# Attention of layer 1: units of four heads by 256 queries, and maxima shared between ScalarE and VectorE

## The edit

A unit is now four heads by 256 queries, so there are eight units of eight steps, and a step has one exponential of 128 x 1024. Scores keep their two pairs of PSUM banks, used by alternate steps. Eight maximum jobs make a unit's maxima; a job is one head and one tile of 128 queries against both halves of the keys. Twelve jobs stand ahead of the first step and one goes into each step after it, until all 64 are done. A plain job is two reductions as before. An assisted job (the first twelve, then two of every eight) multiplies the queries with the difference of the key halves, ScalarE copies that through Relu into SBUF, and one VectorE instruction adds it to the scores of the first half and takes the largest. The first nine of the early jobs also use idle score banks. Spreads of the first two quads are copied by ScalarE, those of the last two by VectorE. The dummy products are gone. Four buffers of probabilities replace three.

```diff
+UNITS1 = 2 * QUADS
+HALF1 = CHUNK // 2
+AHEAD1 = 4
+PROBS1_RING = 4
 SMALL_BANKS = 3
...
+MAX_JOBS = 8
+OTHERS = 3
+PE_FIRST = 0
+TAKE_AT = 0
+SPREAD_BY_VECTOR = 2
+def by_vector(y):
+    x, c = y
+    if x[0] == "max":
+        return not (assisted(x) and c == 1)
+    return x[0] != "shift" and x[1] >= SPREAD_BY_VECTOR
+def max_job(m):
+    v, r = divmod(m, MAX_JOBS)
+    k, at = divmod(r, 4)
+    return ("max", v, (2, 0, 3, 1)[at], k)
+def spread_jobs(g):
+    return [("xq", g), ("xk", g, 0), ("xk", g, 1)]
+def assisted(x):
+    _, v, j, k = x
+    m = MAX_JOBS * v + 4 * k + (2, 0, 3, 1).index(j)
+    return m < MAX_JOBS + AHEAD1 or (j, k) in ASSISTED1
+ASSISTED1 = ((2, 0), (2, 1))
+class Fills1:
+    def __init__(self):
+        tops = [[(max_job(m), c) for c in (1, 0)] for m in range(UNITS1 * MAX_JOBS)]
+        first = MAX_JOBS + AHEAD1
+        self.before = [(x, 0) for x in spread_jobs(0)]
+        for m in range(first):
+            self.before += tops[m]
+            if m == MAX_JOBS:
+                self.before += [(x, 0) for x in spread_jobs(1) + [("shift", 0)]]
+        self.steps = []
+        for t in range(UNITS1 * STEPS1):
+            v, u = divmod(t, STEPS1)
+            parts = list(tops[t + first]) if t + first < len(tops) else []
+            g = v // 2 + 2
+            if v % 2 == 0 and g < QUADS and u % 2 == 1 and u < 6:
+                parts.append((spread_jobs(g)[u // 2], 0))
+            if u == STEPS1 - 3 and v + 1 < UNITS1:
+                parts.append((("shift", v + 1), 0))
+            self.steps.append(parts)
+        self.order = self.before + [y for parts in self.steps for y in parts]
+        self.number = {y: n for n, y in enumerate(self.order)}
+        self.of_read = {y: n for n, y in enumerate(y for y in self.order if by_vector(y))}
+        self.others = [y[0] for y in self.order if y[0][0] == "max" and y not in self.of_read]
+        self.copies_before = [y for y in self.before if y not in self.of_read]
+        self.copies = [[y for y in parts if y not in self.of_read and y[0][0] != "shift"] for parts in self.steps]
+        for t, parts in enumerate(self.steps):
+            for y in parts:
+                if y[0][0] == "shift":
+                    self.copies[t + 1].insert(0, y)
+        self.of_copy = {y: n for n, y in enumerate(self.copies_before + [y for parts in self.copies for y in parts])}
+        self.bank, self.previous, last, rolled = {}, {}, {}, 0
+        for y in self.order:
+            x, c = y
+            m = None if x[0] != "max" else tops.index([(x, 1), (x, 0)])
+            if m is not None and m <= MAX_JOBS and m % 3 < 2:
+                bank = SMALL_BANKS + 2 * (m % 3) + c
+            else:
+                bank = rolled % SMALL_BANKS
+                rolled += 1
+            self.bank[y] = bank
+            self.previous[y] = last.get(bank)
+            last[bank] = y
...
+        probs = [sb(f"probs1_{v}", [P, 4, HALF1], F32) for v in range(PROBS1_RING)]
         context = [sb(f"context{g}", [P, CHUNK], F32) for g in range(QUADS)]
-        maxima = [sb(f"quad_maxima{v}", [P, 4, QUERY_TILES, OWN_CHUNKS], F32) for v in range(2)]
-        top = sb("quad_top", [P, 4, QUERY_TILES], F32)
-        minus_max = sb("quad_minus_max", [P, QUERY_TILES, P], F16)
+        maxima = sb("unit_maxima", [P, UNITS1, 4, 2, OWN_CHUNKS], F32)
+        top = sb("unit_top", [P, 4, 2], F32)
+        larger = [sb(f"larger{v}", [P, CHUNK], BF16) for v in range(2)]
+        others = [sb(f"others{v}", [P, CHUNK], F32) for v in range(OTHERS)]
+        minus_max = sb("unit_minus_max", [P, 2, P], F16)
...
+            def top_scores(y):
+                x, c = y
+                _, v, j, k = x
+                g, half = divmod(v, 2)
+                q0 = half * HALF1 + k * P
+                free(fills.previous[y])
+                if half == 0 and k == 0:
+                    taken(pe, (("xk", g, 1), 0))
+                keys = xk[g][ROWS1[j], c * CHUNK:(c + 1) * CHUNK]
+                if c == 1 and assisted(x):
+                    pe.wait_ge(apart_ready, g + 1)
+                    keys = apart[g][ROWS1[j], :]
+                pe.matmul(bank[fills.bank[y]], xq[g][ROWS1[j], q0:q0 + P], keys, start=True, stop=True, tile_position=(32 * j, 0)).then_inc(fill_ready, 1)
...
+            def score(t, part):
+                v, u = divmod(t, STEPS1)
+                if part == 1:
+                    pe.wait_ge(score_ready, 4 * t + 2)
+                elif t >= 2:
+                    pe.wait_ge(probs_ready, t - 1)
+                else:
+                    for s in range(2):
+                        free(fills.last[SMALL_BANKS + 2 * t + s])
+                if u == 0:
+                    taken(pe, (("shift", v), 0))
+                for s in range(2):
+                    j = 2 * s + part
+                    pe.matmul(scores[t % 2][:, s, part * HALF1:(part + 1) * HALF1], xk[v // 2][ROWS1[j], u * P:(u + 1) * P], xq_shift[v % 2][ROWS1[j], :],
+                              start=True, stop=True, tile_position=(32 * j, 0)).then_inc(score_ready, 1)
+            def pv(t):
+                v, u = divmod(t, STEPS1)
+                if u == 0:
+                    pe.wait_ge(values_ready, v // 2 + 1)
+                    if v >= 1:
+                        pe.wait_ge(o_taken, v)
+                pe.wait_ge(probs_ready, t + 1)
+                for j in range(4):
+                    pe.matmul(o_psum[32 * j:32 * j + 32, :], values[v // 2][:, u, j, :], probs[t % PROBS1_RING][:, j, :],
+                              start=(u == 0), stop=(u == STEPS1 - 1), tile_position=(0, 32 * j)).then_inc(pv_done, 1)
+            for y in fills.before:
+                (top_scores if y[0][0] == "max" else copied)(y)
+            score(0, 0)
+            score(0, 1)
+            for t in range(LAST):
+                if t + 1 < LAST:
+                    score(t + 1, 0)
+                for y in fills.steps[t][0:PE_FIRST]:
+                    (top_scores if y[0][0] == "max" else copied)(y)
                 if t >= 1:
...
                     pv(t - 1)
-            pe.wait_ge(o_taken, QUADS)
+                if t + 1 < LAST:
+                    score(t + 1, 1)
+                for y in fills.steps[t][PE_FIRST:]:
+                    (top_scores if y[0][0] == "max" else copied)(y)
+            pv(LAST - 1)
+            pe.wait_ge(o_taken, UNITS1)
...
+            def take(y):
+                x, c = y
+                src = bank[fills.bank[y]]
+                act.wait_ge(fill_ready, fills.number[y] + 1)
                 if x[0] == "xk":
                     _, g, c = x
-                    nc.scalar.activation(xk[g][:, c * CHUNK:(c + 1) * CHUNK], src[:], ACT.Identity, bias=const(chip, "key_pad")).then_inc(free, 1)
+                    nc.scalar.activation(xk[g][:, c * CHUNK:(c + 1) * CHUNK], src, ACT.Identity, bias=const(chip, "key_pad")).then_inc(copy_taken, 1)
+                elif x[0] == "max":
+                    n = fills.others.index(x)
+                    if n >= OTHERS:
+                        act.wait_ge(max_taken, fills.of_read[(fills.others[n - OTHERS], 0)] + 1)
+                    nc.scalar.activation(others[n % OTHERS][:], src, ACT.Relu).then_inc(copy_taken, 1)
+                elif x[0] == "xq":
+                    nc.scalar.copy(xq[x[1]][:], src).then_inc(copy_taken, 1)
                 else:
...
+                    nc.scalar.copy(xq_shift[x[1] % 2][:], src[:, 0:HALF1]).then_inc(copy_taken, 1)
+            for y in fills.copies_before:
+                take(y)
+            for t in range(LAST):
+                if t >= PROBS1_RING:
+                    act.wait_ge(pv_done, 4 * (t - PROBS1_RING + 1))
+                act.wait_ge(score_ready, 4 * (t + 1))
+                nc.scalar.activation(probs[t % PROBS1_RING][:].rearrange("p j n -> p (j n)"), scores[t % 2][:].rearrange("p s n -> p (s n)"), ACT.Exp, scale=SCALE)\
+                    .then_inc(probs_ready, 1)
+                for y in fills.copies[t]:
+                    take(y)
...
+            nc.gpsimd.memset(maxima[:], LOWEST).then_inc(pads_clear, 1)
+            nc.gpsimd.memset(minus_max[:], 0.0).then_inc(pads_clear, 1)
...
+            def part_keys(g):
+                taken(dve, (("xk", g, 1), 0))
+                nc.vector.tensor_tensor(apart[g][:], xk[g][:, CHUNK:], xk[g][:, 0:CHUNK], ALU.subtract).then_inc(apart_ready, 1)
+            def read(y):
+                x = y[0]
+                if x[0] == "max":
+                    largest(y)
+                    return
+                dve.wait_ge(fill_ready, fills.number[y] + 1)
+                if x[0] == "xk":
+                    _, g, c = x
+                    nc.vector.tensor_scalar(xk[g][:, c * CHUNK:(c + 1) * CHUNK], bank[fills.bank[y]], const(chip, "key_pad"), None, ALU.add).then_inc(max_taken, 1)
+                else:
+                    nc.vector.tensor_copy(xq[x[1]][:], bank[fills.bank[y]]).then_inc(max_taken, 1)
+            def largest(y):
```

(148 more changed lines are left out.)

8 lines of the change are left out of this document (removed).

## What the kernel has to compute

```python
mod = (_silu(L1_c) @ L1_wmod).reshape(L1_c.shape[0], 6, 1, -1)
h = _layernorm(x, axis=-1) * (1 + ca) + sa
x = x + ga * _L1_attn_ref(h, ...)
...
# _L1_attn_ref: 16 heads of width 8 on a row of 1,024 tokens
q = q * cos_pos + _rotate_half_interleaved(q) * sin_pos
k = k * cos_pos + _rotate_half_interleaved(k) * sin_pos
scores = jnp.einsum('bhqd,bhkd->bhqk', q, k) / jnp.sqrt(jnp.asarray(HD, hidden_states.dtype))
probs = jax.nn.softmax(scores, axis=-1)
ctx = jnp.einsum('bhqk,bhkd->bhqd', probs, v)
ctx = ctx.transpose(0, 2, 1, 3).reshape(b, s, d)
```

## Where the time went without the edit

| | |
|---|---|
| time, median of 3 runs | 1335.87 us (1335.4 to 1337.02) |
| span of the profiled execution, slowest core (7) | 1329.1 us |
| spans of all cores in it | 1317.9 to 1329.1 us |
| PE, DVE, ACT, POOL busy | 1220.7, 943.8, 723.9, 801.2 us |
| first and last start of the exponentials of this attention | 1160.2 and 1249.3 us |

### One profiled run, no edit

One profiled execution on the slowest core, in us unless ns is written; L12 is line 12 of the kernel. 1 busy time (PEld: TensorE's weight loads), 2 busy tenths in 40 slices (PEclk: granted clock), 3 DMA queues, 4 the chain that ended last, 5 costly groups with the idle time before them and its releaser, 6 DMA issues. The chain is left out here.

```text
span 1329.1 us, 25517 instructions; the slowest of 8 cores (1317.9 to 1329.1 us)
## 1 busy us (share of the span) xinstructions
PE 1220.7 (92%) x9809; PEld 519.1 (39%) x9809; DVE 943.8 (71%) x2216; ACT 723.9 (54%) x963; POOL 801.2 (60%) x576
## 2 busy tenths in 40 slices
PE   1399999999999999999999999999998898888897
PEld 1244444444444444444444444444434434111243
DVE  2857777767777767777767777777825887778245
ACT  1355655456555555554455545465556773267676
POOL 1446567775577666566665566665575761995066
PEclk9999999999999999999999999999998999579999
DMA  7000000000000000000000000000000001220000
GB/s 233 25 2 17 9 9 9 10 17 10 9 10 9 10 9 1 2 1 2 1 2 1 2 1 2 1 1 1 1 1 1 1 1 72 66 62 17 1 1 9
DMA packets 11372, 21.20 MB, mean 16 GB/s; under 512 B 1116, under 2 KB 5468, under 8 KB 10996
## 3 DMA queue, kind: packets, MB, share of 16 engines
q1 hardware_dynamic: 7092, 17.47, 4.2%
q10 hardware_dynamic: 4160, 2.10, 0.6%
HBM read 19.30 MB, written 0.26 MB: 15 GB/s over the span
## 5 line engine op out<-in xcount | busy, mean ns | idle before, releaser
L1127 POOL TENSOR_TENSOR total<-total,probs 128x1024 f32<-128x1024 f32 (+2 forms) x320 | 547.7, 1712 | 335.5 <-PE o L867 315.8
L989 ACT ACTIVATE probs<-pair_banks 128x1024 f32<-128x1024 f32 (+2 forms) x320 | 240.1, 769 | 301.4 <-PE pair_banks L857 161.2
L1194 DVE CUSTOM_DVE_ANT_0 masked<-pair_banks,consts_sb 128x384 bf16<-128x384 f32 (+3 forms) x512 | 222.8, 487 | 31.9 <-PE pair_banks L896 28.4
L867 PE MATMUL o<-probs,values 128*64 128x512 f32 (+3 forms) x1280 | 242.4, 482 | 0.5 <-ACT probs L989 0.5
L1197 DVE TENSOR_REDUCE maxima<-pair_banks 128x2 f32<-128x1024 f32 x128 | 156.8, 1226 | 20.7 <-PE pair_banks L896 14.5
L1630 POOL TENSOR_TENSOR hidden_low<-active,hidden_high 128x512 f16<-128x512 f32 x100 | 116.5, 1171 | 56.0 <-ACT hidden_high L1597 51.0
L896 PE MATMUL pair_banks<-k_high,q_high 64*128 64x512 f16 (+3 forms) x768 | 127.8, 330 | 7.8 <-DVE maxima L1194 3.0
L841 PE MATMUL pair_banks<-q_high,k_high 64*128 64x512 f16 (+3 forms) x768 | 126.9, 327 | 4.2 <-ACT probs L989 3.5
L857 PE MATMUL pair_banks<-shift,shift_rows 64*128 64x512 f16 (+3 forms) x768 | 125.1, 323 | 0.0
L843 PE MATMUL pair_banks<-q_high,k_low 64*128 64x512 f16 (+3 forms) x768 | 125.1, 323 | 0.0
L845 PE MATMUL pair_banks<-q_low,k_high 64*128 64x512 f16 (+3 forms) x768 | 125.1, 323 | 0.0
(11 more groups left out here) (341 smaller groups left out, 2455.4 us busy)
## 6 DMA issues: line engine op xcount, KB each, us to landing
w_raw<-in_w SPq DMA_DIRECT2D x16, 256.0 KB, 2.7
mlp_raw<-in_up SPq DMA_DIRECT2D x9, 256.0 KB, 2.7
mlp_raw<-in_down SPq DMA_DIRECT2D x9, 256.0 KB, 2.7
xT<-in_xT SPq DMA_DIRECT2D x1, 2048.0 KB, 19.6
tokens<-in_L_attn_x ACTq DMA_DIRECT2D x3, 512.0 KB, 27.2
w_qkv_raw<-in_w_qkv SPq DMA_DIRECT2D x3, 512.0 KB, 15.1
rope_sb<-in_rope SPq DMA_DIRECT2D x1, 1536.0 KB, 8.5
wmod<-in_wmod SPq DMA_DIRECT2D x1, 768.0 KB, 10.8
```

What stands on the lines that cost most here:

```text
L867: pe.matmul(o_psum[DH0 * s:DH0 * (s + 1), c, q0 - c * CHUNK:q0 - c * CHUNK + n], v[i % 2][:, j, s, :], probs_of(i, u)[:, s, :], start=(j = ...
L989: nc.scalar.activation(probs_of(i, u), src[:, :, 0:unit(u)[3]], ACT.Exp, scale=SCALE).then_inc(probs_ready, 1)
L1127: nc.gpsimd.tensor_tensor(acc, acc, probs_of(i, u), ALU.add).then_inc(added, 1)
L1194: nc.vector.tensor_tensor_reduce(masked[turn.bank][:, s, 0:n], src[:, s, 0:n], const(chip, "mask_strip")[:, CHUNK - n:], 1.0, LOWEST, ALU. ...
```

## Expected

VectorE was taken to set the pace: first exponential near 1145 us, then 75 us of loop, 4 us of waits and 13 us without maxima; the last ends near 1237 instead of 1250.3 us, 13 us less: 1323 us, range 1314 to 1332.

## On the chip

The kernel now needs 3.4% more time.

| kernel | median us | ratio to before, 95% interval |
|---|---|---|
| before | 1336.03 (1335.4 to 1337.02, 4 runs) | 1 |
| changed | 1381.12 (1379.34 to 1381.67, 4 runs) | 1.0338 (1.0324 to 1.0353) |

What follows compares the result with a forecast made beforehand.

Steps and rivals of the forecast that it cites:

- The lead-in: Ahead of the first exponential: twelve assisted jobs shared by VectorE and ScalarE let it start near 1145 us, 15 us earlier.
- What sets the loop's pace: Loop of 52 jobs, 13 assisted: VectorE sets the pace with 75 us, against about 64 us for ScalarE.
- The 4 us: In the loop: allowance of 4 us for waits that TensorE causes at the low clock.
- The hope that a denser lead-in would keep the clock up: Ahead of the loop: a denser lead-in could keep the clock high and give some us more.
- The rival: Loop: clock stays near 1.2 GHz, some 40 steps take 2.0 us, not 1.45; 22 us more, 1345 us; slower: 0.08.

## Review

### Why the prediction was wrong

The main cause of the 45 us is the order of the maximum products, which leaves TensorE's clock low in the loop. The changed kernel puts the two maximum products of a head, one for each half of the keys, into one short step. They use the same 32 rows of the array and run one behind the other (1.06 us for both at the low clock, where two products in different rows took 0.63 us). The granted clock then stays at 0.50, 1.2 GHz, through nearly the whole loop, and TensorE sets the pace. With only the order of those products changed, so that the two of a step belong to two heads, the kernel took 1331.52 us instead of 1381.12 us, at clock 0.79 to 1.00 from 1180 us on.

An estimate of the parts: at the low clock the new order shortens the bare step from 2.19 to 1.76 us, 22 us in 52 steps. The rest of the 50 us, more than half, is what the higher clock gives. At the full clock the pair of one head costs little: a bare step with it took 1.22 us, of which the exponential is 1.02 us.

Point by point:

- **The lead-in.** It was forecast that the first exponential would come 15 us earlier, because twelve jobs shared between ScalarE and VectorE replace a chain of plain ones. From the start of the attention to the first exponential it took 17.4 us instead of 30.5 us: 13.1 us gained. This step came out nearly as forecast.
- **What sets the loop's pace.** It was forecast that VectorE would, with 75 us for 52 steps, plus 4 us for waits at a low clock, 1.52 us a step. Here the prediction failed. The cost of VectorE's instructions was sized well (reduction 0.686 us, new instruction 0.691 us), but the reductions waited 43.9 us for products. From 1200 to 1280 us of the slowest core 31.96 us of exponentials ran, 31 of 1.024 us, so a step took 2.56 us with everything in it; a bare step took 2.19 us. From first to last exponential the loop grew from 89.1 us to 144.7 us, where about 92 us had been forecast.
- **The clock.** The 4 us took for granted that the clock would rise soon after the loop's start, as it had before. It rose only for short times. In one of them, 16 us at 1.00, 10.13 us of exponentials ran, ten of them, so a step took 1.6 us with everything in it, close to the 1.52 us: the sum was about right for a clock that the kernel did not get. The hope that a denser lead-in would keep the clock up fell too: on the slowest core it read 0.50 from 1142 us on, 5 us after the attention's start.
- **TensorE was never summed.** The prediction counted VectorE and ScalarE per step and not TensorE at the low clock. Its value products (1.08 us in the trace after), two maximum products that can't overlap (1.06 us) and what shows of the scores are the 2.19 us, against the 1.52 us of the forecast. This is the term that was missing.
- **The rival.** The strongest way to slower, the clock staying low through the loop, is what happened. Slower by any way had been given 0.08, and the price was too small: 2.0 us a step for some 40 steps, 22 us above the forecast, where a step took 2.56 us and the loop 53 us more than forecast. Its reason, banks freed by two engines in turn, was not the one: TensorE waited hardly at all (busy 21.70 of 23 us).

Other causes were tried. Removing the dummy products from the kernel before left it at 1333.17 us in its one run. Giving the kernel before the same pairs of one head left it at 1336.22 us, ratio 0.9997 (0.9980 to 1.0014). In its step of 3.86 us products of other rows run beside those pairs, and the order alone costs nothing there. It costs in the changed kernel, whose step is finer; which other part of the change it needs for that was not tested. Cutting the products of the changed kernel to half their columns, which makes the bare step 1.77 us, as short as with two heads, gave 1347.33 us, 1.0135 of a kernel before of 1328.63 us, with the clock mostly at 0.50 on the slowest core. Adding a product of 128 rows by 512 columns to each step of the kernel with two heads made the bare step at the low clock 2.63 us, longer than the 2.19 us of the changed kernel; yet its clock rose and stood at 1.00 from 1180 us on, and it took 1334.79 us, 1.0064 of that same 1328.63 us. The same product added to the changed kernel left the clock at 0.50 and gave 1419.59 us. So it is not the length of TensorE's step, but the order of the pair. That sharing the rows is what matters in this order fits all runs; it was not separated from the order in any other way.

The Trainium skill, "TensorE: Matmul & The Clock Gate", section "What's actually happening", says that activity releases the throttle. Taken as TensorE's busy time, this case does not agree: 21.70 of 23 us busy, and 39.35 of 40 us with that product added, both at 0.50. What exactly the clock responds to is left open here; shown is only that the order of the products moves it.

Even with the clock mostly repaired the change brought nothing that was measured for certain, 0.9974 (0.9940 to 1.0008) instead of the 0.990 that 1323 us would have been. The attention itself did get shorter: from its start to the last exponential it took 108.4 to 114.8 us on the eight cores, 114.0 to 119.7 us before. But in that execution the slowest core began it at 1135.9 us, after a stretch at clock 0.81 (1129.7 us in the profile before), had 10 us at 0.50 in the middle of its loop and began its last exponential at 1250.6 us, against 1249.3 us.

### What to carry to other kernels

When products use only some rows of the array, order them so that neighbours use different rows, above all after a step has been made finer: then there is less beside them to overlap. Sum TensorE's part of a step at the half clock as well, and if it comes out above the engine that should set the pace, price the case in which the clock never rises with that sum. Here a busy TensorE was no sign of a full clock, so read the granted clock of the very stretch.

### What the hardware showed that was not expected

- A full product of 128 rows and 512 columns added to each step did not raise the clock of the changed kernel (0.50, 1419.59 us), while the same addition to the kernel with pairs of two heads went with the steadiest clock of all variants of the changed kernel (1.00 from 1180 us on).
- That product costs more than a maximum product run behind another, which adds 0.43 us at the low clock: it made the bare step there 0.87 us longer in both kernels (2.19 to 3.06 us and 1.76 to 2.63 us).
- A third level of 0.81 appeared ahead of the attention in the changed kernel on cores 0, 1, 4 and 5 and not on the others (core 6: 1.00 in the same stretch). It also appeared on core 0 of the kernel before without its dummy products. The Trainium skill, "TensorE: Matmul & The Clock Gate", section "Seeing it yourself", tells of a current limit at 13/16 that takes a whole die; here it held two cores of each die.
- The short rises of the clock in the changed loop come with or right after products of 128 rows that spread the later quads, but not every such product is followed by one (on core 5 those at 1203 and 1209 us are not). On core 3, the spread products alone (PE and PEld busy, then the clock):

```profile
1158.00:1164.00 6.00, 1.46 (x4) 0.41 (x4) 0.68 0.14 44
1164.00:1170.00 6.00, 0.00 (x0) 0.00 (x0) 0.89 0.31 88
1170.00:1180.00 10.00, 0.61 (x2) 0.13 (x2) 0.50 0.19 53
```

  There the clock was back at 0.50 from 1170 us on. A product of 128 rows in every step did not keep it up; why is open.
